# A dynamic 3x3 convolution: taps stored by output half, the middle row mixed by VectorE and ScalarE, row parts added by DMA

## The chip, the core and the metric

One core of one Trainium2 chip runs the whole program. The metric is the time of one execution on the device in microseconds (us). The engines are named as the profile names them: PE is TensorE, DVE is VectorE, ACT is ScalarE, POOL is GpSimd, SP is SyncE. POOL, SP and ACT also issue DMA transfers, each in the order of its own program.

## The reference

The input x has 16 samples of 256 channels and 56 x 56 points. Each sample is normed in 32 groups of 8 channels. A small attention takes the mean of every normed channel, multiplies by a 4 x 256 matrix, adds a bias and passes a sigmoid: four weights for each sample. With them four 3 x 3 weight tensors are mixed into one, the sample is convolved with it, and x is added.

```python
pooled = jnp.mean(x, axis=(2, 3))                  # x here is the normed sample
att = jax.nn.sigmoid(pooled @ att_w.T + att_b)     # [16, 4]
agg_w = jnp.einsum('nk,kocij->nocij', att, weight) # weight [4, 256, 256, 3, 3]
out = jax.vmap(conv_one)(x, agg_w)                 # 3x3, stride 1, padding 1
return x_in + out
```

## The kernel before

The 256 channels are two halves of 128 partitions (`c` of the input, `o` of the output), and the 56 rows two chunks of 28. Along the rows the convolution is done by a transform with 6 points for 4 output rows: DVE makes from the normed rows six transformed planes V (`v_single`, `v_pair`), and from the three tap rows six transformed taps U (`u_pair`, and `u_high` alone for points 0 and 5). Each plane is then split in a high and a low f16 part: ACT writes the high part (`v_high`, `u_high`), DVE subtracts it and writes the low part (`v_low`, `u_low`).

PE works in groups, `group(n, k, o)`: sample, slot `k` (0 to 5 are the six points of chunk 0 in the order 1, 3, 2, 4, 0, 5; 6 to 11 those of chunk 1) and output half. A group is 18 matmuls into one PSUM bank, 24 groups make a sample. The results go back to rows in several takes: ACT copies slots 0 and 1 to two row sums TA and TB (`take_first`) and slots 2 and 3 to the inner output rows in X (`take_pair`); DVE adds slots 2 and 3 to TA and TB (`take_other`), adds TA and TB to the inner rows in X (`add_rows`), and joins slots 4 and 5 with them to the outer rows (`take_edge`). A bank is free for its next group only when its takes are done.

The taps of a sample come from `mix_tile`: four small matmuls for each of 9 tiles of 512 columns, which ACT copies to G (`take_taps`). The weights are f32 at first and become pairs of f16, two tiles a sample, over the first five samples (`SPLIT`); a tile in pairs takes 12 matmuls.

X holds two samples. When a chunk's rows of one output half are ready, POOL adds the input by an accumulating DMA (`add_input`, L1382), SP stores the chunk (L402) and, when the store is done, loads the same chunk of the sample after next into its place (L399). ACT takes the statistics of the next sample from its rows as they arrive (`sums`, `squares`), DVE makes group mean and variance from them in a chain of small instructions (`channel_stats`, `group_shift`, `group_variance`, `norm_scale`), ACT norms the rows in place (`norm`), and the attention follows.

All engines run lists that are written out by hand for the first sample and repeat for the others (`epoch`). An engine takes its list strictly in order: an instruction that waits holds up all behind it. POOL's list of a sample is one all-reduce for the attention (`weigh`) and the four `add_input`.

Of the kernel before, what the change touches and what calls it, by code (L numbers as in the profile page):

```python
# [25 lines left out]
WG = CT * KS * TAPS  # L26
# [9 lines left out]
ATT_SCALE = 2048.0  # L36
W_TOP = 2.0 ** 14
# [30 lines left out]
]  # L71
E_LATER = [
# [28 lines left out]
V_HI_SECOND = [
    (0, 2), (0, 1), (0, 3), (0, 4), (0, 0), (0, 5), (1, 2), (1, 1), (1, 3), (1, 4), (1, 5), (1, 0)
]
V_HI_LATER = [
    (0, 1), (0, 2), (0, 3), (0, 4), (0, 0), (0, 5), (1, 2), (1, 1), (1, 3), (1, 4), (1, 5), (1, 0)
]
V_HI = (V_HI_FIRST, V_HI_SECOND, V_HI_LATER)
U_HI_FIRST = [
    (0, 1), (0, 2), (1, 1), (1, 2), (1, 5), (1, 3), (0, 5), (0, 0), (1, 4), (1, 0), (0, 3), (0, 4)
]  # L110
U_HI_LATER = [
    (0, 1), (0, 2), (1, 1), (1, 2), (1, 3), (1, 0), (1, 5), (0, 3), (1, 4), (0, 5), (0, 0), (0, 4)
]
U_HI = (U_HI_FIRST, U_HI_LATER)
TAKES_ACT_FIRST = [
    (0, 0), (0, 1), (1, 1), (1, 0), (3, 1), (2, 0), (3, 0), (2, 1), (6, 0), (7, 0), (6, 1), (8, 0), (7, 1),
    (8, 1), (9, 0), (9, 1)
]
TAKES_ACT_LATER = [
    (0, 1), (0, 0), (1, 0), (1, 1), (2, 0), (2, 1), (3, 0), (3, 1), (6, 0), (6, 1), (7, 0), (7, 1), (8, 1),  # L120
    (8, 0), (9, 0), (9, 1)
]
TAKES_ACT = (TAKES_ACT_FIRST, TAKES_ACT_LATER)
TAKES_DVE_FIRST = [
    ("other", 2, 0), ("other", 2, 1), ("other", 3, 0), ("other", 3, 1), ("edge", 4, 0), ("edge", 4, 1),
    ("edge", 5, 0), ("rows", 3, 0), ("edge", 5, 1), ("rows", 3, 1), ("other", 8, 1), ("other", 9, 0),
    ("other", 8, 0), ("rows", 9, 0), ("other", 9, 1), ("edge", 10, 1), ("edge", 11, 0), ("rows", 9, 1),
    ("edge", 10, 0), ("edge", 11, 1)
]
TAKES_DVE_LATER = [  # L130
    ("other", 2, 0), ("other", 2, 1), ("other", 3, 0), ("other", 3, 1), ("edge", 4, 1), ("edge", 4, 0),
    ("edge", 5, 0), ("rows", 3, 1), ("edge", 5, 1), ("rows", 3, 0), ("other", 8, 1), ("other", 8, 0),
    ("other", 9, 0), ("rows", 9, 0), ("other", 9, 1), ("edge", 10, 0), ("edge", 10, 1), ("rows", 9, 1),
    ("edge", 11, 0), ("edge", 11, 1)
]
TAKES_DVE = (TAKES_DVE_FIRST, TAKES_DVE_LATER)
GROUP_ORDER_FIRST = [
    (0, 0), (2, 0), (0, 1), (1, 0), (1, 1), (2, 1), (3, 1), (3, 0), (4, 0), (4, 1), (5, 1), (6, 0), (5, 0),
    (6, 1), (7, 0), (8, 0), (7, 1), (8, 1), (9, 0), (9, 1), (10, 1), (10, 0), (11, 0), (11, 1)
]  # L140
GROUP_ORDER_LATER = [
    (0, 0), (0, 1), (1, 0), (1, 1), (2, 1), (2, 0), (3, 0), (3, 1), (4, 0), (4, 1), (5, 0), (5, 1), (6, 1),
    (6, 0), (7, 0), (7, 1), (8, 0), (8, 1), (9, 0), (9, 1), (10, 0), (10, 1), (11, 0), (11, 1)
]
GROUP_ORDER = (GROUP_ORDER_FIRST, GROUP_ORDER_LATER)
SUMS_FIRST = [
    ("x", 0, 0), ("sq", 0, 0), ("x", 0, 1), ("sq", 0, 1), ("sq", 1, 1), ("x", 1, 1), ("x", 1, 0), ("sq", 1,
    0)
]
SUMS_LATER = [  # L150
    ("x", 0, 0), ("sq", 0, 0), ("x", 0, 1), ("sq", 0, 1), ("x", 1, 0), ("sq", 1, 0), ("x", 1, 1), ("sq", 1,
    1)
]
SUMS = (SUMS_FIRST, SUMS_LATER)
TAKES_DVE_LAST = [
    ("other", 2, 0), ("other", 2, 1), ("other", 3, 0), ("other", 3, 1), ("edge", 4, 1), ("edge", 4, 0),
    ("edge", 5, 0), ("rows", 3, 1), ("edge", 5, 1), ("rows", 3, 0), ("other", 8, 1), ("other", 8, 0),
    ("other", 9, 0), ("other", 9, 1), ("rows", 9, 0), ("rows", 9, 1), ("edge", 10, 0), ("edge", 10, 1),
    ("edge", 11, 0), ("edge", 11, 1)
]  # L160

MAXED = [1, 4, 6]

SPLIT = ((8, 7), (6, 5), (4, 3), (2, 1), (0,))
NE, NV, NU = len(E_LATER), len(V_LO_LATER), len(U_LO_LATER)
NA, ND, NS = len(TAKES_ACT_LATER), len(TAKES_DVE_LATER), len(SUMS_LATER)
EB = 4

PART = 512
FULL, REST = divmod(WG, PART)  # L170
assert CT == 2 and CT * REST == PART and NE % EB == 0
MIX_BANKS = 3
TAKES = CT * FULL + 1
TILE_TAKES = (FULL + 1, TAKES)

SLAB = JT * PART


def conv_kernel(nc, x_cols, x_flat, w, att_wt, att_b, out_flat):
    with ExitStack() as ctx:  # L180
        def sb(name, shape, dt):
            return ctx.enter_context(nc.sbuf_tensor(name, shape, dt))

        def sem(name):
            return ctx.enter_context(nc.semaphore(name))

# [1261 lines left out]
```

## Time and profile before

| what | value |
|---|---|
| median of 3 runs | 1294.76 us (1293.24 to 1295.53) |
| span of the profiled execution | 1293.8 us |
| PE busy | 1257.1 us (97%) |
| DVE busy | 1182.8 us (91%) |
| ACT busy | 952.0 us (74%) |
| POOL busy | 73.5 us (6%) |

The profiled execution is one of its own, and its span, from the first to the last instruction, is what the sums are made against; it lies 1.0 us under the median of the runs. Busy time counts instructions at work, not waits, and a share over the whole span says nothing about which engine was waited for in a stretch.

### The profile page before, as it was taken

The numbers are of one execution on the slowest core, as the hardware profiler recorded it, in microseconds if no ns is written. First come the engines' busy times: TensorE is split into PE (matmuls) and PEld (weight loads), VectorE is DVE, ScalarE is ACT, GpSimd is POOL, SyncE is SP. The second block draws the span as 40 slices with busy tenths as digits, with TensorE's granted clock in tenths as the row PEclk, the third lists the DMA queues.
The fourth block names the chain that finished last, engine by engine and source line by source line (L and its number), as shares of the span: only waits on it lengthen the run. The fifth ranks groups of instructions, "written<-read, shape, count | busy, mean of one in ns | idle before, by whom it ended". The sixth has DMA issues, their size and how long they took to land.

```text
span 1293.8 us, 22659 instructions
## 1 busy us (share of the span) xinstructions
PE 1257.1 (97%) x8612; PEld 724.6 (56%) x8612; DVE 1182.8 (91%) x1791; ACT 952.0 (74%) x1540; POOL 73.5 (6%) x99
## 2 busy tenths in 40 slices
PE   2899999999999999999999999999999999999999
PEld 0455555555555555555555555555555555555555
DVE  6999999999999998989989898998989999898993
ACT  4986796977968687786868778777786868768531
POOL 0000000000000000000000000000000000000000
PEclk9999999999999999999999999999999999999999
DMA  9315645457454545535355553545535355553345
GB/s 379 127 66 154 184 109 141 159 151 218 107 133 126 148 135 154 153 76 140 96 150 154 130 133 92 132 129 154 153 76 145 95 149 151 154 126 81 92 110 146
DMA packets 31212, 178.15 MB, mean 138 GB/s; under 512 B 3712, under 2 KB 4224, under 8 KB 28800
## 3 DMA queue, kind: packets, MB, share of 16 engines
q1 hardware_dynamic: 20880, 117.49, 24.6%
q0 software_dynamic: 8928, 49.78, 22.7%
q10 hardware_dynamic: 1296, 9.44, 1.7%
q8 instruction: 69, 1.13, 0.4%
q14 instruction: 39, 0.32, 0.1%
HBM read 115.87 MB, written 51.38 MB: 129 GB/s over the span
## 4 chain that ended last, share of the span: by engine, by line
PE 70%; DVE 11%; ACT 8%; DMA 5%; issue 5%; SPq 0%; DVEq 0%; ACTq 0%; POOL 0%
PE pM L503 56%; PE pS L503 8%; PE pG L474 6%; DMA X<-x_cols_dram 3%; DMA X<-x_flat_dram 3%; ACT X L1105 2%; DVE E L663 2%; ACT Vs L1047 1%; DVE T L626 1%; DVE Us L676 1%; DVE Vs L681 1%; DVE T L657 1%; DVE E L649 1%; ACT unused L1136 1%; DVE X L792 1%
## 5 line engine op out<-in xcount | busy, mean ns | idle before, releaser
L503 PE MATMUL pM<-Vs,Us 128*128 128x385 f16 (+1 forms) x6048 | 1008.7, 328 | 4.7 <-DVE Us L676 2.3
L503 PEld LDWEIGHTS pM<-Vs,Us 128*128 128x128 f16 x6048 | 590.3, 98 | 416.2 <-issue 13.3
L1047 ACT CAST Vs<-E 128x784 f16<-128x784 f32 x192 | 159.0, 842 | 129.8 <-PE pM L503 52.2
L626 DVE SCALAR_TENSOR_TENSOR T<-X 128x784 f32<-128x784 f32 x192 | 180.3, 967 | 17.6 <-ACT X L1105 16.2
L681 DVE TENSOR_TENSOR Vs<-E,Vs 128x784 f16<-128x784 f32 x192 | 182.5, 968 | 1.9 <-ACT Vs L1047 1.8
L1062 ACT ACTIVATE Us<-E 128x768 f16<-128x768 f32 x120 | 97.7, 838 | 91.1 <-DVE E L663 90.7
L503 PE MATMUL pS<-Vs,Us 128*128 128x385 f16 (+1 forms) x864 | 150.0, 328 | 0.7 <-ACT TA L1075 0.7
L474 PE MATMUL pG<-W,D 128*32 128x512 f16 (+1 forms) x1628 | 104.2, 411 | 28.1 <-DVE D L762 24.1
L649 DVE SCALAR_TENSOR_TENSOR E<-T 128x784 f32<-128x784 f32 x128 | 119.1, 972 | 2.2
L1136 ACT ACTIVATE unused<-X,small 128x784 int8<-128x784 f32 x120 | 113.8, 948 | 7.4
L663 DVE SCALAR_TENSOR_TENSOR E<-G,T 128x768 f32<-128x768 f32 x128 | 117.0, 955 | 2.2
L503 PEld LDWEIGHTS pS<-Vs,Us 128*128 128x128 f16 x864 | 84.4, 98 | 58.8 <-issue 1.5
L676 DVE SCALAR_TENSOR_TENSOR Us<-E,Us 128x768 f16<-128x768 f32 x120 | 111.8, 952 | 1.5
L1123 ACT ACTIVATE unused<-X 128x784 int8<-128x784 f32 x120 | 102.2, 852 | 14.0 <-DMA X<-x_cols_dram 11.5
L1105 ACT ACTIVATE X<-X,small 128x1624 f32<-128x1624 f32 x64 | 108.1, 1732 | 5.3 <-DVE small L741 5.2
L1382 POOL DMA_DIRECT2D X<-x_flat_dram x62 | 55.1, 888 | 684.6 <-DVE X L792 396.9
L1083 ACT ACTIVATE X<-pM,small 128x392 f32<-128x392 f32 x112 | 63.4, 580 | 37.2 <-PE pM L503 37.1
L474 PEld LDWEIGHTS pG<-W,D 128*32 128x32 f16 (+1 forms) x1628 | 42.9, 99 | 85.2 <-DVE D L762 24.1
L1099 ACT ACTIVATE G<-pG 128x512 f32<-128x512 f32 x144 | 83.0, 600 | 5.7 <-PE pG L474 2.5
L657 DVE SCALAR_TENSOR_TENSOR T<-G 128x768 f32<-128x768 f32 x64 | 61.0, 953 | 4.4 <-ACT G L1099 2.6
L626 DVE SCALAR_TENSOR_TENSOR E<-X,T 128x784 f32<-128x784 f32 x64 | 62.4, 975 | 2.2
L676 DVE SCALAR_TENSOR_TENSOR Us<-G,Us 128x768 f16<-128x768 f32 x60 | 55.8, 951 | 0.0
(89 smaller groups left out, 687.6 us busy)
## 6 DMA issues: line engine op xcount, KB each, us to landing
X<-x_cols_dram SPq DMA_DIRECT2D x64, 840.0 KB, 5.8
X<-x_flat_dram POOLq DMA_DIRECT2D x62, 784.0 KB, 8.0
out_dram<-X SPq DMA_DIRECT2D x62, 784.0 KB, 4.1
W<-w_dram SPq DMA_DIRECT2D x9, 1024.0 KB, 19.4
G<-W ACTq DMA_DIRECT2D x9, 1024.0 KB, 7.3
X<-x_flat_dram SPq DMA_DIRECT2D x2, 784.0 KB, 4.9
out_dram<-X SPq DMA_DIRECT2D x2, 392.0 KB, 3.3
out_dram<-X SPq DMA_DIRECT2D x4, 196.0 KB, 2.7
```

Source lines behind the costliest of these rows:

```text
L474: mm = pe.matmul(pG[CI * j:CI * (j + 1), m % MIX_BANKS, :], held, moved, start=(not a and not b), stop=(a != 0), tile_position=(0, CI * j))
L503: mm = pe.matmul(bank(k, o)[:, TR * first:TR * last], Us[:, j, a, c, o, kx, :], v_in(j, b, c, kx), start=(at < 2 and i == 0), stop=(i == 3 ...
L626: return dve.scalar_tensor_tensor(out=dst, in0=a, scalar=scale, in1=d, op0=ALU.mult, op1=ALU.add)
L649: dve.scalar_tensor_tensor(out=dst, in0=T2[:, :], scalar=POINT[j + m], in1=T1[:, :], op0=ALU.mult, op1=ALU.add).then_inc(e_ready, 1)
L663: dve.scalar_tensor_tensor(out=dst, in0=G[:, c, :, 1, :], scalar=scale, in1=halves(t), op0=ALU.mult, op1=last).then_inc(e_ready, 1)
L676: dve.scalar_tensor_tensor(out=u_flat(j, 1, c), in0=src, scalar=scale, in1=u_flat(j, 0, c), op0=ALU.mult, op1=ALU.subtract).then_inc(u_lo, 1)
L681: dve.tensor_tensor(v_out(j, 1), e_buf(n, ("V", chunk, j)), v_out(j, 0), ALU.subtract).then_inc(v_lo, 1)
L1047: act.copy(v_out(j, 0), e_buf(n, ("V", chunk, j))).then_inc(v_hi, 1)
L1062: act.activation(u_flat(j, 0, c), src, ACT.Copy, scale=scale).then_inc(u_hi, 1)
L1105: act.activation(y, y, ACT.Identity, bias=shift[:, c:c + 1], scale=rstd[:, c:c + 1]).then_inc(normed[chunk], 1)
L1123: act.activation(unread(), src, ACT.Copy, scale=1.0 / (H * W), accum_out=s1[:, c, 2 * chunk + h:2 * chunk + h + 1]).then_inc(sums_ready, 1)
L1136: act.activation(unread(), src, ACT.Square, bias=nk[:, c:c + 1], accum_out=s2[:, c, 2 * chunk + h:2 * chunk + h + 1]).then_inc(sums_ready, 1)
```

## The change

Taps. G and U are ordered by output half, and a group waits only for the taps of its own half. PE mixes only the tap rows 0 and 2, 6 tiles for 9; the middle row is made from weights that stay in f32 (`W_PART`): ACT multiplies the first of four (`begin_part`), DVE adds three more (`add_part`), for each half. `SPLIT` covers three samples for five. The scale of the weights is found for each half by itself at the start.

Rows. DVE's `add_rows` becomes a DMA from POOL that accumulates TA and TB, now side by side in one tile `TT`, on the inner rows in X (392 KB for one chunk and half; the last chunk of the last sample stays on DVE). [...] `take_first` and `add_input` wait for the rows that the DMA added.

Order. All lists are new. One `epoch` of the lists now begins elsewhere: PE's with slots 10 and 11 of sample n, then the mix of n+1 and slots 0 to 9 of n+1. The DVE instructions of statistics and of V and U are single steps that stand between others, and `sums` and `squares` stand at other places in ACT's list. Scratch results of the first sample's weight bound go to U in halves, and small tiles share one tile. At the start DVE norms one half of a chunk (`norm_too`), and 72 matmuls that kept PE's clock up (`keep_clock`) are gone.

The first piece is of the diff (new functions whole but for their waits on earlier results); the second is how the new lists run, of one sample, around what was moved.

```diff
-SPLIT = ((8, 7), (6, 5), (4, 3), (2, 1), (0,))
+SPLIT = ((5, 4), (3, 2), (1, 0))
+EDGES_SCALED_LATER = [
+    (0, 4, 0), (0, 5, 1), (0, 4, 1), (0, 5, 0), (0, 10, 0), (0, 11, 1), (0, 11, 0), (0, 10, 1)
+]
...
+            def add_rows(n, b, k, o):
+                chunk = k // NC
+                pool.wait_ge(dve_took, reached(TAKES_DVE, n, [("other", k - 1, o), ("other", k, o)]))
+                pool.dma_start(y_flat(b, chunk, o)[:, U:(M - 1) * U], TT[:, o, :, :].rearrange("p i u -> p (i u)"),
+                               accum_op=ALU.add).then_inc(rows_added[chunk][o], 16)
...
             def add_input(n, b, chunk, o):
 
                 k = NC * chunk
-                pool.wait_ge(dve_took, dve_count(n, [("rows", k + 3, o), ("edge", k + 4, o), ("edge", k + 5, o)]))
+                pool.wait_ge(rows_added[chunk][o], 16 * (n + 1))
+                pool.wait_ge(edge_scaled, reached(EDGES_SCALED, n, [(k + 4, o), (k + 5, o)]))
...
+            def add_part(n, o, k):
...
+                combine(taps(o, 1), W_PART[:, o, k, :], att4[:, k:k + 1], taps(o, 1)).then_inc(part_added, 1)
...
+            def begin_part(n, o):
...
+                act.activation(taps(o, 1), W_PART[:, o, 0, :], ACT.Copy, scale=att4[:, 0:1]).then_inc(part_begun, 1)
...
+            def scale_edge(n, b, k, o):
+                r, scale = (0, 1.0 / B2) if k % NC == 4 else (M - 1, A2)
+                y = out_rows(b, k // NC, o, r)
+                act.wait_ge(dve_took, reached(TAKES_DVE, n, [("edge", k, o)]))
+                act.mul(y, y, scale).then_inc(edge_scaled, 1)
...
             def take_first(n, k, o):
...
                 if k >= NC:
+                    act.wait_ge(dve_took, reached(TAKES_DVE, n, [("edge", edge, o)]))
+                    act.wait_ge(rows_added[0][o], 16 * (n + 1))
...
+                    act.wait_ge(rows_added[1][o], 16 * n)
```

POOL: `add_rows(n,3,0)`, `add_rows(n,3,1)`, `weigh(n+1)`, `add_input(n,0,0)`, `add_input(n,0,1)`, `add_rows(n,9,0)`, `add_rows(n,9,1)`, `add_input(n,1,0)`, `add_input(n,1,1)` (the arguments of `add_input` are chunk and half).

SP: as before, the two stores of a chunk, then the two loads into their places.

PE, slot_half: 10_0, mix 0, 2, 1, 11_0, mix 3, 4, 11_1, mix 5, 10_1, then of the next sample 0_0, 1_0, 2_0, 3_0, 1_1, 0_1, 3_1, 2_1, 4_0, 5_1, 4_1, 5_0, 6_0, 6_1, 7_0, 7_1, 8_0, 9_0, 8_1, 9_1.

ACT, with what stands between cut, from the end of one sample's slots to the end of the next's:

```python
                    v_high(n + 1, 0, 3)
                take_pair(n, b, 9, 1)
                if more:
                    begin_part(n + 1, 1)
                scale_edge(n, b, 4, 1)
                scale_edge(n, b, 5, 0)
...
                    take_first(n + 1, 0, 0)
...
                    take_first(n + 1, 1, 0)
                    scale_edge(n, b, 10, 1)
...
                take_pair(n, b, 2, 1)
                if more:
                    squares(n + 1, 1 - b, 1, 0)
                v_high(n, 1, 1)
                if more:
                    sums(n + 1, 1 - b, 1, 1)
...
                    sums(n + 1, 1 - b, 1, 0)
                    squares(n + 1, 1 - b, 1, 1)
                    off_squares(n + 1)
                v_high(n, 1, 3)
```

DVE, in the middle of a sample:

```python
                v_end(n, b, 1, 4)
                v_end(n, b, 1, 3)
                if more:
                    channel_mean(n + 1)
                    channel_total(n + 1)
                    turn_sums(n + 1, "turn")
                    add_eights(n + 1, "eights", "turn")
                take_edge(n, b, 4, 0)
                if more:
                    group_means(n + 1)
                    turn_means(n + 1)
                    own_variance(n + 1)
                    mean_offset(n + 1)
                take_edge(n, b, 5, 0)
                if more:
                    offset_square(n + 1)
                v_low(n, 1, 3)
```

## Rows read from the trace of the kernel before

**Rows 1.** The page: span, busy time of each engine, the chain's shares by line.

```profile
span 1293.8 us, 22659 instructions
...
PE 1257.1 (97%) x8612; PEld 724.6 (56%) x8612; DVE 1182.8 (91%) x1791; ACT 952.0 (74%) x1540; POOL 73.5 (6%) x99
...
PE pM L503 56%; PE pS L503 8%; PE pG L474 6%; DMA X<-x_cols_dram 3%; DMA X<-x_flat_dram 3%; ACT X L1105 2%; DVE E L663 2%; ACT Vs L1047 1%; DVE T L626 1%; DVE Us L676 1%; DVE Vs L681 1%; DVE T L657 1%; DVE E L649 1%; ACT unused L1136 1%; DVE X L792 1%
```

**Rows 2.** Windows, one steady period: busy of PE, PEld, DVE, ACT, POOL; PEclk, DMA share.

```profile
438.10:515.20 77.10, 77.10 (x542) 44.90 (x540) 71.41 (x110) 58.71 (x97) 4.63 (x5) 1.00 0.49 129
```

**Rows 3.** The chain that ended last, steady stretch: start, length, what.

```profile
500.98 5.94 PE pG L474 x108
...
578.11 5.94 PE pG L474 x108
```

**Rows 4.** Timeline of PE: start, length, instruction; first group, samples 0 and 8, end.

```profile
51.79 4.79 PE L503 MATMUL pM<-Vs,Us 128*128 128x392 f16 x18 [2.33 <-DVE Us L676]
...
116.64 9.06 PE L503 MATMUL pM<-Vs,Us 128*128 128x392 f16 x54
...
738.24 6.10 PE L503 MATMUL pM<-Vs,Us 128*128 128x392 f16 x36
...
1269.77 9.05 PE L503 MATMUL pM<-Vs,Us 128*128 128x392 f16 x54
```

**Rows 5.** Timeline of POOL: its DMA issues of one period, with the idle time ahead.

```profile
721.84 0.89 POOL L1382 DMA_DIRECT2D X<-x_flat_dram  x1 [3.45 <-DVE X L780]
729.16 0.89 POOL L1382 DMA_DIRECT2D X<-x_flat_dram  x1 [6.42 <-issue]
756.38 0.87 POOL L1382 DMA_DIRECT2D X<-x_flat_dram  x1 [26.33 <-DVE X L792]
763.44 0.89 POOL L1382 DMA_DIRECT2D X<-x_flat_dram  x1 [6.18 <-issue]
```

**Rows 6.** Waits of POOL in all: us in total, times, longest.

```profile
POOL X L1382 <- issue: 196.8, 31, 7.2
```

**Rows 7.** Timeline of SP: stores (L402) and loads (L399) of one chunk.

```profile
763.14 9.42 SPq L402 DMA_DIRECT2D out_dram<-X  x2
772.60 4.05 SPq L399 DMA_DIRECT2D X<-x_cols_dram  x2
```

**Rows 8.** DMA issues in 567.3:574.1 (with its queue), 763.4:772.5, 772.6:782.6, whole span.

```profile
q0 software_dynamic: 144, 0.80, 66.5%
X<-x_flat_dram POOLq DMA_DIRECT2D x1, 784.0 KB, 6.8
...
X<-x_flat_dram POOLq DMA_DIRECT2D x1, 784.0 KB, 8.8
...
X<-x_cols_dram SPq DMA_DIRECT2D x2, 840.0 KB, 5.1
...
out_dram<-X SPq DMA_DIRECT2D x4, 196.0 KB, 2.7
```

**Rows 9.** Timeline of ACT and DVE around the statistics of one sample.

```profile
778.44 0.86 ACT L1123 ACTIVATE unused<-X 128x784 int8<-128x784 f32 x1 [0.90 <-DMA X<-x_cols_dram]
...
782.51 0.57 ACT L1083 ACTIVATE X<-pM,small 128x392 f32<-128x392 f32 x1
...
787.16 0.16 DVE L703 TENSOR_REDUCE col<-s 128x2 f32<-128x8 f32 x1
```

**Rows 10.** Groups of instructions: count, busy us and mean ns, idle before.

```profile
L663 DVE SCALAR_TENSOR_TENSOR E<-G,T 128x768 f32<-128x768 f32 x128 | 117.0, 955 | 2.2
...
L1083 ACT ACTIVATE X<-pM,small 128x392 f32<-128x392 f32 x112 | 63.4, 580 | 37.2 <-PE pM L503 37.1
...
L792 DVE SCALAR_TENSOR_TENSOR X<-pM,small,TA 128x392 f32<-128x392 f32 x64 | 39.8, 621 | 4.9 <-PE pM L503 3.3
...
L780 DVE SCALAR_TENSOR_TENSOR X<-TB,X 128x392 f32<-128x392 f32 x64 | 35.8, 559 | 0.5
...
L895 DVE TENSOR_REDUCE small<-W 128x1 f32<-128x2048 f32 x3 | 6.8, 2278 | 0.0
```

More of the change, by code:

```diff
@@ new lines, in places @@
+def places(first, later, last=None, has=None):
+    order = []
+    for n in range(N):
+        now = last if last and n == N - 1 else later
+        for ahead, *item in (first if n == 0 else now):
+            sample = ahead if n == 0 else n + ahead
+            if sample < N and (has is None or has(sample, *item)):
+                order.append((sample, *item))
+    return {item: i + 1 for i, item in enumerate(order)}, order
+GROUPS_AT_FIRST = [
[5 rows of a table added]
+]
+GROUPS_AT_LATER = [
[3 rows of a table added]
+]
+GROUPS_AT = places(GROUPS_AT_FIRST, GROUPS_AT_LATER)
@@ L136 @@
[L136 to L144, printed above, removed]
@@ L1271, in epoch @@
-                take_pair(n, b, 9, 1)
-                if more:
-                    u_high(n + 1, 1, 1)
+                    norm(n + 1, 1 - b, 1, 1)
+                    scale_edge(n, b, 10, 0)
+                    v_high(n + 1, 0, 4)
+                    u_high(n + 1, 0, 1)
+                    take_taps(n + 1, 5)
+                    take_taps(n + 1, 4)
+                    u_high(n + 1, 0, 3)
+                    scale_edge(n, b, 11, 1)
+                    scale_edge(n, b, 11, 0)
+                    take_taps(n + 1, 3)
@@ L1314, in _ @@
[L1314 removed]
+            take_pair(0, 0, 3, 1)
+            take_pair(0, 0, 2, 0)
+            v_high(0, 0, 0)
             u_high(0, 1, 0)
[L1316 to L1317 removed]
+            take_pair(0, 0, 2, 1)
+            take_pair(0, 0, 3, 0)
             norm(0, 0, 1, 1)
[L1319 to L1324 removed]
@@ L1341, in _ @@
             norm(1, 1, 0, 1)
             v_high(0, 1, 4)
-            v_high(0, 1, 0)
-            w_high(0, 1)
-            norm(1, 1, 1, 0)
-            v_high(0, 1, 5)
             take_first(0, 6, 0)
             norm(1, 1, 0, 0)
+            w_high(0, 0)
+            take_first(0, 6, 1)
+            exponential(1)
             take_first(0, 7, 0)
-            take_first(0, 6, 1)
-            take_taps(1, 0)
+            v_high(0, 1, 5)
+            begin_part(1, 0)
             norm(1, 1, 1, 1)
-            take_taps(1, 1)
@@ L1354, in _ @@
-            take_taps(1, 2)
+            w_high(0, 1)
             take_pair(0, 0, 8, 0)
+            take_pair(0, 0, 9, 0)
+            v_high(0, 1, 0)
+            scale_edge(0, 0, 5, 0)
             take_first(0, 7, 1)
             v_high(1, 0, 2)
+            scale_edge(0, 0, 5, 1)
+            scale_edge(0, 0, 4, 0)
+            begin_part(1, 1)
+            take_pair(0, 0, 9, 1)
             v_high(1, 0, 1)
-            take_taps(1, 3)
-            take_taps(1, 4)
-            v_high(1, 0, 3)
@@ new lines, in _ @@
+            norm(1, 1, 1, 0)
+            scale_edge(0, 0, 4, 1)
+            v_high(1, 0, 4)
+            u_high(1, 0, 1)
+            u_high(1, 0, 3)
+            take_taps(1, 5)
+            u_high(1, 0, 0)
+            u_high(1, 0, 4)
+            scale_edge(0, 0, 11, 0)
+            take_taps(1, 4)
+            take_taps(1, 3)
+            take_first(1, 1, 0)
+            scale_edge(0, 0, 10, 1)
+            scale_edge(0, 0, 10, 0)
+            u_high(1, 0, 2)
+            u_high(1, 1, 0)
```

1699 lines of the change are left out of this document (1043 added, 656 removed), and 34 rows, old and new, of tables (E_FIRST, E_LATER, E_MADE_FIRST, E_MADE_LATER).

## The prediction

> **What bounds the kernel now.** I read the page first [rows 1]: PE is busy 97%, DVE 91%, and the chain that ended last is mostly groups of matmuls, with small shares for the transfers of x. Then one period by windows [rows 2]: PE 77.10 of 77.10 us, DVE 71.41, ACT 58.71, at full clock. The chain gives the period exactly: the mix of one sample starts at 500.98, the next at 578.11, 77.13 apart, and a mix takes 5.94 [rows 3]. So a group takes (77.13 - 5.94) / 24 = 2.966. In the steady stretch the end is set by PE alone, and a mix that PE does not do is worth its time, as long as nothing else needs more than PE does.
>
> What may need more is the way of the rows: edges, `add_input`, store, load, statistics, norm. For it I read POOL's queue. A pair of `add_input` is never out together: the second is issued 7.32 and 7.06 after the first, with an idle of over 6 us that no engine ends [rows 5], 31 times in the execution [rows 6]; SP's store, which waits for the first to land, goes 0.30 ahead of the second issue (763.14 and 763.44) [rows 5, 7]. POOL thus holds back one accumulating DMA until the one before has landed. Alone such a DMA takes 6.8 to landing, with a store beside it 8.8 [rows 8]. Before the change POOL had two of these at a time and long rests between the pairs.
>
> **The change part by part.** *Mix.* 6 tiles for 9: 5.94 x 6 / 9 = 3.96, PE saves 1.98 a sample. PE's floor is 24 x 2.966 + 3.96 = 75.1 a period.
>
> *DVE.* Six `add_part` of 768 columns, priced like the taps' combination (0.955, some 0.9 behind one another), add 5.4; eight row additions at 0.559 go, some 3.9 behind one another [rows 10]. With three small attention steps (about 0.5) DVE goes from 71.4 [rows 2] to some 73.4 of 75.1; what the small steps gain by standing between large ones, up to a microsecond, I leave out. It fits if its waits are under 2 us.
>
> *ACT.* Two `begin_part` and eight `scale_edge` (like the 392-column copy, 0.58 [rows 10]) less three `take_taps` of about 0.6: 58.7 + 4.6. Hidden under PE's groups, in ACT's rest of 12 us; without that cover it would be the 4.6.
>
> *Rows by DMA.* Now POOL has eight DMAs a sample, one at a time. I set 0 at the end of slot 9 of half 1 and follow the lists. `take_pair(9,1)`, `begin_part` and two `scale_edge` must pass before `add_input(0,0)` may go: 0.58 + 0.84 + 2 x 0.55 = 2.5. The bill from there:
>
> - `add_input(0,0)`, next issue after 7.2, `add_input(0,1)` with a store beside it 8.8 + 0.3 = 9.1 [rows 5, 8].
> - `add_rows(9,0)` and `(9,1)`. Before has no such transfer. In the 6.8 of an `add_input` alone its queue fills the 16 engines for 66.5%, 4.5 us, and 2.3 are fixed [rows 8]. Half the bytes: 2.3 + 2.25 + 0.3 = 4.85 from issue to next issue. Lower bound: 2.7, the quickest landing of any transfer (196 KB), + 0.3 = 3.0. Upper: 4.85 + 2.0, what a store beside cost the `add_input`, = 6.85. Loads and a store of chunk 0 fall in this time, so I take the bare price and half of that, for both together 10.7 (bounds 6.0 and 13.7).
> - `add_input(1,0)` to the landing of the second load of chunk 1: in before the issue is at 756.38, SP's second load is issued at the end of its row, 772.60 + 4.05, less the issue itself, some 776.2, and lands 4.4 later (5.1 is the mean of both, the first took 5.8 until ACT went on at 778.44) [rows 5, 7 to 9]: 24.3.
>
> Sum L = 2.5 + 7.2 + 9.1 + 10.7 + 24.3 = 53.8: then the last rows of the next sample are in place. Before, the same landing stood at 780.6 - 744.3 (the end of slot 9, 738.24 + 6.10 [rows 4]) = 36.3.
>
> *Statistics.* They do stand later: `channel_mean` was at 787.16 - 744.3 = 42.9 [rows 9]. In the new order it follows slot 5. PE reaches slot 7 at 15.8 (slots 10, 11 and the mix) + 14 x 2.966 = 57.3. Behind the load ACT has still `sums(1,1)`, `sums(1,0)`, `squares(1,1)`, three of four passes that took 782.51 - 778.44 = 4.07 for one half [rows 9]: 6.1. Then DVE runs mean, total, turn, eights, an edge (0.62 [rows 10]), four small steps, an edge, one more, and `v_low(1,3)`: some 3.7 with overlap. Only then may slot 7 of half 0 start: L + 9.9. The wait costs nothing up to L = 47.4; I expect 53.8, 6.4 late. Behind the waiting `sums` on ACT stand `v_high(1,3)`, `(1,4)` and `take_first(6,*)`; behind the waiting `channel_mean` on DVE the edges 4_0 and 5_0 and all later V planes: PE waits for both.
>
> The period is then L + 9.9 + six groups to the end of slot 9 (17.8) = 81.5. `take_first(0,0)` of the next sample is late too: it waits for `add_rows(9,0)`, 2.5 + 16.3 + 5 = 23.8 against slot 0's end at 18.8, and slot 2 behind it. That stall lies inside the same 81.5 and is not added.
>
> The Trainium skill, page "DMA: Bandwidth & Descriptors", section "Anatomy of one DMA — SWDGE (gpsimd) path", prices a DMA issued by GpSimd at about 2.0 us and its bytes over 436 GB/s; the trace does not agree for this accumulating one, 3.8 by the formula against 6.8 [rows 8]. With its 2.9 for the row transfer in place of mine L would be 49.5, the period 77.2.
>
> *Start and end.* First group at 51.79 [rows 4]. DVE gets two more maxima (2.28 each [rows 10]), six `add_part`, one norm; against it, a first group needs one half's taps and bound only. I take the start as equal. Slot 9 of sample 0 ended at 116.64 + two thirds of 9.06 = 122.7 [rows 4]; the mix of sample 1, at least 5.9, was ahead of it and is now behind: 116 (110 to 124). Sample 15 has no statistics to wait for: 75.1 and about 2 for the late `take_first`, 77. After the last slot 9 before has 1293.8 - 1278.8 = 15.0 [rows 1, 4]; now half 1 of slot 10 comes last and three edges follow it, 16.5. `w_high` and `w_low` run for fewer samples (nothing, hidden).
>
> Sum: 116 + 14 x 81.5 + 77 + 16.5 = 1350.5 of span, and 1.0 for the median of the runs over this span: 1351.5.
>
> **The rivals.** *PE sets the end, faster.* If POOL lets a row transfer go out beside an `add_input`, it costs little more than its data, 2 us or less for each, L stays at 47.4 or under, and the period is 75.1 to 76: 209.5 + 14 x 75.1 = 1261, to 1275. For it: rows need half the bytes. Against: the wait is the same 31 times of 31 [rows 6]. It decides at a period of 77.45, that is L = 49.8, 6.6 for both row transfers together; between 6.0 and 6.6 it is hardly faster, 1288 to 1294.
>
> *Row transfers of 3 us.* By the lower bound of the bill the period is 76.8 and the time 1286, a little faster. For it: nothing shows the price of such a transfer. Against: the same queue needs 6.8 for twice the bytes. By the price on the Trainium skill's page "DMA: Bandwidth & Descriptors" (same section) the time would be 1291; no row here shows it.
>
> *DVE becomes the bound.* 73.4 of work and 4 us of waits for taps, logits and late edges: 77.4, 1294, no change. For it: DVE is at 93% of its period now. Against: a late DVE waits less.
>
> *ACT's order adds.* With L late, norm, exponential and `v_high(n+1,0,3)` stand ahead of `take_pair(9,1)` on ACT, and the next bill starts later than 2.5. Some 2 us a period more: 1380.
>
> **How the numbers follow.** Forecast (POOL's row of DMAs, with or without ACT's 2 us) 0.70, its own range 1305 to 1395; faster by the first rival 0.14, by short transfers 0.06; DVE or balance at no change 0.10, of it half within 0.2% (2.6 us, about what a measurement of this kernel tells from none) and half above. So faster 0.20, same 0.07, slower 0.73. Range 1270 to 1400: it leaves out the best of the first rival and a tail of contention.
>
> **What would show it.** Right: in POOL's timeline eight issues a period, each after the landing of the one before; in the waits, ACT's statistics pass held by the x load for some 5 us a sample, DVE's reduction held by ACT, PE idle ahead of slot 7; the mix 81 to 82 apart, 72 matmuls in it. Wrong: mixes 75 to 76 apart, or row additions issued within 2 us of an `add_input`; or PE's stalls on U from DVE, which would be the third rival. The start is wrong if slot 9 of sample 0 ends outside 110 to 124.

## The result and the profile after

The changed kernel takes 1450.54 us, median of four runs (1442.90 to 1457.84), against 1295.14 for the kernel before on the same chip (1293.24 to 1295.56): a ratio of 1.1201, 95% interval 1.1160 to 1.1242. It is slower, as forecast, but by 12% where 4.4% was forecast, and the time lies outside the range. The profiled execution took 1457.84 with a span of 1456.1.

The page of the changed kernel: span, busy time, matmul groups with the idle time ahead of them.

```profile
span 1456.1 us, 21911 instructions
...
PE 1263.9 (87%) x8016; PEld 708.7 (49%) x8016; DVE 1175.4 (81%) x1819; ACT 974.9 (67%) x1593; POOL 129.0 (9%) x170
...
L734 PE MATMUL pM<-Vs,Us 128*128 128x385 f16 (+1 forms) x6048 | 1055.9, 337 | 141.0 <-ACT TT L1574 111.1
```

No engine is near its limit now; before, PE was at 97% [rows 1]. One steady period by windows (columns as in [rows 2]):

```profile
643.00:731.40 88.40, 79.42 (x505) 44.47 (x504) 70.70 (x111) 60.72 (x102) 7.53 (x9) 0.94 0.52 131
```

By this window the period is 88.4 us where before had 77.10, PE idles 9 us of it, and the granted clock, 1.00 before, is 0.94. Where PE idles, in its timeline (start, length, instruction, idle ahead and what ended it):

```profile
633.85 9.05 PE L734 MATMUL pM<-Vs,Us 128*128 128x392 f16 x54
642.74 3.12 PE L734 MATMUL pS<-Vs,Us 128*128 128x392 f16 x18
...
655.39 0.83 PE L705 MATMUL pG<-W,D 128*32 128x512 f16 x12
656.16 9.06 PE L734 MATMUL pM<-Vs,Us 128*128 128x392 f16 x54
671.84 31.51 PE L734 MATMUL pM<-Vs,Us 128*128 128x392 f16 x180 [6.63 <-ACT TT L1574]
...
711.80 7.77 PE L734 MATMUL pM<-Vs,Us 128*128 128x392 f16 x36 [2.24 <-DVE Vs L931]
719.40 3.12 PE L734 MATMUL pS<-Vs,Us 128*128 128x392 f16 x18
722.37 9.05 PE L734 MATMUL pM<-Vs,Us 128*128 128x392 f16 x54
731.25 3.13 PE L734 MATMUL pS<-Vs,Us 128*128 128x392 f16 x18
```

Slot 9 of half 1 ends at 642.9 and again at 731.4, 88.5 later. Between them are the two stalls that the prediction named, at slot 2 and at slot 7. Not every period has both. In the twelve that begin with the mixes of samples 3 to 14 slot 2 waits each time, 6.5 to 9.1 us. Slot 7 waits 2.2 us or more in six of them (periods of 88.5 to 92.8) and 0.6 or nothing in the other six (85.5 to 87.4). So two chains with the same beginning, one that ends at slot 2 and one that ends at slot 7, are nearly of one length here, and the later one sets the period.

POOL's issues of that period answer to [rows 5]:

```profile
646.77 0.92 POOL L1919 DMA_DIRECT2D X<-x_flat_dram  x1 [14.72 <-ACT X L1588]
653.84 0.88 POOL L1919 DMA_DIRECT2D X<-x_flat_dram  x1 [6.15 <-issue]
662.42 0.89 POOL L1911 DMA_DIRECT2D X<-TT  x1 [7.70 <-issue]
671.32 0.88 POOL L1911 DMA_DIRECT2D X<-TT  x1 [8.01 <-issue]
675.54 0.89 POOL L1919 DMA_DIRECT2D X<-x_flat_dram  x1 [3.34 <-issue]
683.26 0.88 POOL L1919 DMA_DIRECT2D X<-x_flat_dram  x1 [6.82 <-issue]
```

L1919 is `add_input`, L1911 `add_rows`: six accumulating DMAs in a row, each behind the one before. SP's stores and loads beside them (columns as in [rows 7]):

```profile
653.54 8.93 SPq L611 DMA_DIRECT2D out_dram<-X  x2
662.52 4.11 SPq L607 DMA_DIRECT2D X<-x_cols_dram  x2
682.96 8.95 SPq L611 DMA_DIRECT2D out_dram<-X  x2
691.96 4.90 SPq L607 DMA_DIRECT2D X<-x_cols_dram  x2
```

ACT is held first by the row transfer, then by the late load of x:

```profile
671.11 0.59 ACT L1574 ACTIVATE TT<-pM,small 128x392 f32<-128x392 f32 x1 [10.18 <-DMA X<-TT]
...
699.54 0.95 ACT L1653 ACTIVATE unused<-X,small 128x784 int8<-128x784 f32 x1 [6.50 <-DMA X<-x_cols_dram]
```

Over the whole execution, the waits (us in all, times, longest); POOL's held-back issues cost 196.8 before [rows 6], 532 now. PE waits 111.1 us for ACT's copies into TT, mostly at slot 2, and 21.7 for DVE's V planes, mostly at slot 7:

```profile
POOL X L1911 <- issue: 299.1, 44, 9.3
...
POOL X L1919 <- issue: 233.0, 42, 7.8
...
ACT TT L1574 <- DMA X<-TT: 156.8, 15, 12.7
...
PE pM L734 <- ACT TT L1574: 111.1, 18, 9.1
ACT unused L1653 <- DMA X<-x_cols_dram: 73.8, 14, 7.2
...
PE pM L734 <- DVE Vs L931: 21.7, 11, 4.3
```

The tail is longer too. After the last slot 9 (its end at 1430.4) the first input addition still has to come, held by ACT's scaling of an edge; the stores follow it:

```profile
1432.55 0.89 POOL L1919 DMA_DIRECT2D X<-x_flat_dram  x1 [25.73 <-ACT X L1588]
1439.75 0.88 POOL L1919 DMA_DIRECT2D X<-x_flat_dram  x1 [6.31 <-issue]
```

### The profile page after: what moved, and what is told of

It is laid out like the page before. It is cut to its first block and busy times, and to the rows that moved or that the text cites. A ratio compares the mean times of both kernels' runs of the same rounds, so it can differ in the third digit from the quotient of the medians.

```text
span 1456.1 us, 21911 instructions
## 1 busy us (share of the span) xinstructions
PE 1263.9 (87%) x8016; PEld 708.7 (49%) x8016; DVE 1175.4 (81%) x1819; ACT 974.9 (67%) x1593; POOL 129.0 (9%) x170
## 5 line engine op out<-in xcount | busy, mean ns | idle before, releaser
L734 PE MATMUL pM<-Vs,Us 128*128 128x385 f16 (+1 forms) x6048 | 1055.9, 337 | 141.0 <-ACT TT L1574 111.1
L734 PEld LDWEIGHTS pM<-Vs,Us 128*128 128x128 f16 x6048 | 598.9, 100 | 596.5 <-issue 190.0
L1574 ACT ACTIVATE TT<-pM,small 128x392 f32<-128x392 f32 x112 | 64.9, 579 | 191.7 <-DMA X<-TT 156.8
L1653 ACT ACTIVATE unused<-X,small 128x784 int8<-128x784 f32 x120 | 113.6, 947 | 77.3 <-DMA X<-x_cols_dram 73.8
L1640 ACT ACTIVATE unused<-X 128x784 int8<-128x784 f32 x120 | 102.5, 854 | 9.2 <-DMA X<-x_cols_dram 5.0
L705 PE MATMUL pG<-W,D 128*32 128x512 f16 (+1 forms) x1104 | 76.2, 410 | 31.9 <-DVE D L1121 31.9
L1911 POOL DMA_DIRECT2D X<-TT x62 | 54.7, 883 | 548.9 <-issue 299.1
L1919 POOL DMA_DIRECT2D X<-x_flat_dram x62 | 55.2, 891 | 489.0 <-ACT X L1588 256.0
L873 DVE SCALAR_TENSOR_TENSOR G<-W_PART,small,G 128x768 f32<-128x768 f32 x96 | 97.0, 1010 | 0.0
L1600 ACT ACTIVATE G<-pG 128x512 f32<-128x512 f32 x96 | 52.3, 591 | 38.4 <-PE pG L705 38.2
L873 DVE SCALAR_TENSOR_TENSOR TT<-pM,small,TT 128x392 f32<-128x392 f32 x112 | 69.4, 621 | 9.5 <-ACT X L1581 9.3
L873 DVE SCALAR_TENSOR_TENSOR X<-pM,small,TT 128x392 f32<-128x392 f32 x112 | 68.1, 616 | 9.0 <-PE pM L734 8.9
```

Source lines behind the costliest of these rows:

```text
L705: mm = pe.matmul(pG[CI * j:CI * (j + 1), m % MIX_BANKS, :], held, moved, start=(not a and not b), stop=(a != 0), tile_position=(0, CI * j))
L734: mm = pe.matmul(bank(k, o)[:, TR * first:TR * last], Us[:, o, j, a, c, kx, :], v_in(j, b, c, kx), start=(at < 2 and i == 0), stop=(i == 3 ...
L873: return dve.scalar_tensor_tensor(out=dst, in0=a, scalar=scale, in1=d, op0=ALU.mult, op1=ALU.add)
L1574: act.activation(dst, bank(k, o), ACT.Copy, scale=unscale(n, o, k % NC)).then_inc(act_took, 1)
L1640: act.activation(unread(), src, ACT.Copy, scale=1.0 / (H * W), accum_out=s1[:, c, 2 * chunk + h:2 * chunk + h + 1]).then_inc(sums_ready, 1)
L1653: act.activation(unread(), src, ACT.Square, bias=nk[:, c:c + 1], accum_out=s2[:, c, 2 * chunk + h:2 * chunk + h + 1]).then_inc(sums_ready, 1)
```

## The experiments

The theory: in each period POOL's row of transfers, then the load, then the statistics, then slot 7 make one chain (the bill), and its undersized terms are the whole error. The rivals: the stall at slot 2 counts by itself, the clock, or DVE. "Period" is taken from the last f16 mix of sample 1 to the last mix of sample 15, divided by 14; for the changed kernel it is (1360.41 - 126.33) / 14 = 88.15. One f32 mix of sample 1 comes still later, which makes every period in the table some 0.3 us too long, the same for all. Each time of e1 to e13 is of one run; the kernel before took 1293.33 to 1296.72 beside them. The trace of the changed kernel is of the slowest of its four runs, which differ by 14.9 us, that is 1.1 us in each of 14 periods; a difference of that size between two rows of the table says little.

| run | time, us | period, us |
|---|---|---|
| changed kernel | 1450.54 | 88.15 |
| e1 rows left out | 1327.58 | 79.34 |
| e2 a row addition first | 1434.77 | 87.02 |
| e3 edges earlier | 1372.34 | 82.86 |
| e4 transfers in halves | 1401.79 | 84.39 |
| e5 no late statistics | 1409.28 | 84.76 |
| e6 e1 and e5 | 1308.94 | 78.13 |
| e7 rows by GpSimd, e3 | 1323.64 | 79.04 |
| e8 e2, e3, e4 | 1345.77 | 80.95 |
| e9 chunk 1's rows by VectorE, e3 | 1277.42 | 76.13 |
| e10 e9, inputs in halves | 1273.28 | 75.90 |
| e11 chunk 1's rows by GpSimd, e3 | 1309.94 | 78.27 |
| e12 e11, inputs in halves | 1307.91 | 78.25 |
| e13 e9 without e3 | 1328.18 | 79.26 |

**e1, row additions left out.**

```diff
-                pool.dma_start(y_flat(b, chunk, o)[:, U:(M - 1) * U], TT[:, o, :, :].rearrange("p i u -> p (i u)"), accum_op=ALU.add)
-                    act.wait_ge(rows_added[1][o], 16 * n)
```

> The two row additions by DMA of each sample are left out, and with them the waits for them; the inner rows of the output then lack the outer taps' products. Chain theory: the changed kernel's period of 88.4 us is the bill of GpSimd's queue, then the late load, then the statistics; the two row transfers stand in it with 8.6 + 8.9 = 17.5 us. Without them the load lands 17.5 us earlier, which is more than the 88.4 - 75.1 = 13.3 us that TensorE leaves over, so TensorE sets the period: 75 to 77 us, and 1255 to 1285 us in all. Rival, VectorE's own work and the taps by halves set the period (VectorE is 81% busy): 84 us a period or more, 1390 us or above. Rival, the price of the rows lies in the stall of ScalarE's first mix alone (TensorE idle 6.6 us ahead of slot 2): 6.6 us a period, about 1355 us.

The period falls by 8.8 us, more than the slot 2 stall alone could give, less than the chain theory said. (The 17.5 us of that theory are too many: its 8.6 is the price of the input ahead of the row transfers, and the two row transfers take 13.1 from issue to issue.) Something else holds it at 79.3; POOL's inputs show what (chunk 0's, then chunk 1's):

```profile
677.19 0.91 POOL L1915 DMA_DIRECT2D X<-x_flat_dram  x1 [13.27 <-ACT X L1586]
684.43 0.87 POOL L1915 DMA_DIRECT2D X<-x_flat_dram  x1 [6.33 <-DVE TT L873]
693.05 0.88 POOL L1915 DMA_DIRECT2D X<-x_flat_dram  x1 [7.75 <-issue]
705.43 0.87 POOL L1915 DMA_DIRECT2D X<-x_flat_dram  x1 [11.49 <-issue]
```

With the rows gone, the first input of chunk 1 goes out at 693.05, together with SP's loads of chunk 0 (issued from 693.49), and now it is the one that is slow: 12.4 us to the next issue, where it took 7.7 in the changed kernel. e13 comes back to this.

**e2, a row addition ahead of the inputs.**

```diff
+                if more:
+                    add_rows(n, b, 9, 0)
                 add_input(n, b, 0, 0)
                 add_input(n, b, 0, 1)
                 if more:
-                    add_rows(n, b, 9, 0)
```

> The first row addition is issued ahead of the two input additions of chunk 0 in place of behind them; the number and size of the transfers is unchanged. ScalarE's first mix then waits some 15 us less for it, so the idle 6.6 us of TensorE ahead of slot 2 goes. Chain theory: the last of GpSimd's eight transfers, and so the late load and the statistics, come no earlier; what is won in front of slot 2 is lost again in front of slot 7; the period stays within 2 us of 88.4, and the time between 1420 and 1455 us. Rival, the two stalls add up: 6 us less a period, about 1365 us.

As the chain theory said: 87.02. In PE's timeline in a period slot 2 no longer waits (one run of 234 matmuls), and the idle time stands behind it:

```profile
652.94 38.91 PE L734 MATMUL pM<-Vs,Us 128*128 128x392 f16 x234
698.39 5.14 PE L734 MATMUL pS<-Vs,Us 128*128 128x392 f16 x18 [6.54 <-DVE Vs L931]
```

The 6.63 us ahead of slot 2 were inside the bill, not beside it; removing them gave 1.1 us a period, no more than the runs of the changed kernel differ. The chain to slot 7 sets the period then.

**e3, the edges scaled earlier** (`scale_edge` is ACT's multiplication of one outer row by its scale).

```diff
                 scale_edge(n, b, 4, 0)
                 scale_edge(n, b, 5, 1)
+                scale_edge(n, b, 4, 1)
+                scale_edge(n, b, 5, 0)
                 if more:
                     v_high(n + 1, 0, 2)
...
                     begin_part(n + 1, 1)
-                scale_edge(n, b, 4, 1)
-                scale_edge(n, b, 5, 0)
```

> ScalarE scales the two last edges of chunk 0's end right behind the two before them, ahead of the next sample's norms, so that GpSimd's first addition can start 2 to 4 us earlier; nothing else moves. Chain theory: each us that the first addition starts earlier comes off the period, 2 to 4 us, and off the tail as well (the last sample's additions stood 7 to 9 us later than the mix of their rows): 1385 to 1425 us. Rival, the load's lateness is not what sets the period (the stall at slot 2 is): under 1 us a period and the tail alone, 1435 to 1450 us.

1372.34, below the interval: POOL's first input goes at 690.86, 2.1 us ahead of the end of slot 9 (693.0) instead of 3.9 behind it. So the bill starts 6.0 earlier, and 5.3 come off the period. The rival that expected only the tail to gain is out.

**e4, each accumulating transfer in two halves of 64 partitions.**

```diff
-                pool.dma_start(y_flat(b, chunk, o), x_flat[n][:, o, chunk, :],
+                for h in range(2):
+                    ps = slice(P // 2 * h, P // 2 * (h + 1))
+                    pool.dma_start(y_flat(b, chunk, o)[ps], x_flat[n][ps, o, chunk, :],
```

> Each accumulating transfer of GpSimd is issued as two of 64 partitions each, the same bytes in all. The theory that a transfer is held back until the descriptors of the one before have left (GpSimd idle 7 to 9 us ahead of each issue): halves are issued at half the distance, the first half moves while the second's descriptors are written, and the late load lands as early or up to 5 us earlier: 1380 to 1450 us. Rival, each issue has a fixed price of its own of 2 us or more, which is paid once more for each transfer: six more on the bill in front of the load, 12 us a period, 1600 us or above. In both, only the chain through the load makes the time move at all.

84.39, in the first theory's interval. In POOL's timeline three halves go out one behind another, and only the fourth waits. The third row is SP's store, which waits for both halves of the first input:

```profile
709.72 2.55 POOL L1923 DMA_DIRECT2D X<-x_flat_dram  x3 [13.44 <-ACT X L1588]
717.99 0.80 POOL L1923 DMA_DIRECT2D X<-x_flat_dram  x1 [5.72 <-issue]
...
717.74 7.39 SPq L611 DMA_DIRECT2D out_dram<-X  x2
```

The fourth goes out 0.25 us after the second has landed (717.74 to 717.99), while the third is still on its way (it lands at 719.7). So POOL does wait for a landing, but not always for that of the transfer directly before. In the whole run at most three halves are out at a time, and in the changed kernel never two of its 124 whole transfers. The limit is not one of bytes: three halves of an input are 1176 KB, while two whole row transfers, 784 KB, never go out together. What it is counted in was not measured. Both kernels are built with `dynamic_dma_scratch_size=512`; whether another value lets more go out was not tried.

**e5, the statistics of chunk 1 from chunk 0's rows.**

```diff
-                return [own_rows(b, chunk, c, W // 2 * h, W // 2 * (h + 1)) for h in range(2)]
+                return [own_rows(b, 0, c, W // 2 * h, W // 2 * (h + 1)) for h in range(2)]
```

> The sums and squares of chunk 1 read the rows of chunk 0, which have long landed, so ScalarE's statistics no longer wait for the late load; the norm of chunk 1 waits for its own load. The statistics of chunk 1 are then those of other data; all transfers and additions stay. Chain theory: the stall ahead of slot 7 goes, the one ahead of slot 2 (the first row addition holds ScalarE's first mix, TensorE idle 6.6 us) stays, and the clock stays lower for less long: a period of 82 to 85 us, 1365 to 1410 us. Rival, the two stalls replace each other (what is gained at slot 7 is lost at slot 2, as the row addition of the next period waits for GpSimd's queue): a period within 2 us of 88.2, over 1425 us.

84.76 as the chain theory said: with the link to slot 7 cut, the row addition's stall at slot 2 sets the period alone, as PE's timeline shows:

```profile
651.62 31.54 PE L734 MATMUL pM<-Vs,Us 128*128 128x392 f16 x180 [7.87 <-ACT TT L1574]
```

**e6, e1's and e5's edits together.**

> The row additions left out, as in the run without them, and the statistics of chunk 1 taken from the rows of chunk 0 besides. Without row additions the period was still 79.3 us against TensorE's 75.1 of work. Theory that the rest is the load's chain through the statistics (ScalarE waited 12.6 + 7.2 us in three periods for the two loads): the period falls to 76 to 78 us, 1280 to 1305 us. Rival, VectorE's order and its 70.8 us of work in the period keep TensorE waiting whatever the loads do: 79 us again, 1320 to 1330 us.

1308.94 lies between the two intervals: the late statistics of chunk 1 were still 1.2 us of e1's period. What holds the rest can be read in e6's trace. Its statistics still wait for the loads of chunk 0, and in ACT's list `take_first`, which PE needs, stands behind them: the second load of chunk 0 lands at 538.98, ACT's sum starts at 539.05, its copy to TT at 540.99, and PE's next group, released by that, at 541.70. The same passes of ACT with their idle time, here (L1640) and in e9 (L1649), where the loads come earlier:

```profile
L1640 ACT ACTIVATE unused<-X 128x784 int8<-128x784 f32 x120 | 102.7, 856 | 60.4 <-DMA X<-x_cols_dram 36.7
...
L1649 ACT ACTIVATE unused<-X 128x784 int8<-128x784 f32 x120 | 102.5, 854 | 7.3 <-DMA X<-x_cols_dram 3.2
```

**e7, rows added by GpSimd's own instruction, edges earlier.**

```diff
-                pool.dma_start(y_flat(b, chunk, o)[:, U:(M - 1) * U], TT[:, o, :, :].rearrange("p i u -> p (i u)"), accum_op=ALU.add)
+                y = y_flat(b, chunk, o)[:, U:(M - 1) * U]
+                pool.tensor_tensor(y, TT[:, o, :, :].rearrange("p i u -> p (i u)"), y, ALU.add)
```

> The rows are added by GpSimd's own addition of 128x672 f32 in place of its DMA, and ScalarE scales chunk 0's last two edges earlier, as in the run with that alone (period 82.9 us, 1372 us). Theory that the price is the transfers held back one behind the other in the queue, 8.6 to 8.9 us each: a GpSimd addition takes 1 to 3 us, two of them before the late load, so that it lands some 11 us earlier; the period falls to 78 to 80 us as without rows, 1315 to 1335 us. Rival, GpSimd and VectorE get in each other's way, and VectorE, with 71 us of work in the period, slows by over 10%: 83 us or more, 1375 us or above.

1323.64, in the first interval (the added rows are 128x784, not 672). The rival is right in kind but not in size: DVE's busy time is 1259.9 us against 1174.0 in e3, and one of its groups, which reads two tensors, takes 1242 ns where it took 951 in e3:

```profile
L1912 POOL TENSOR_TENSOR X<-TT,X 128x784 f32<-128x784 f32 x62 | 175.6, 2848 | 435.5 <-DVE TT L873 320.9 <-DVE X L873 74.0 <-issue 40.6
...
L913 DVE SCALAR_TENSOR_TENSOR E<-G,T 128x768 f32<-128x768 f32 x128 | 155.3, 1242 | 0.0
```

The Trainium skill, page "SBUF — State Buffer", section "SBUF: two separate sides", says that GpSimd and a VectorE instruction with two SBUF inputs take turns on one pair of ports, for a whole instruction each; this trace agrees: of the 128 instructions of that group 29 ran beside a GpSimd addition and took 2242 ns in the mean, the other 99 took 949.

**e8, e2, e3 and e4 together.**

> Three edits that each took something off are put together: the edges scaled earlier (5.3 us off the period alone), the first row addition at the head of the queue (1.1 alone), and each transfer in two halves (3.8 alone). Chain theory: what the three take off is the same bill in front of the late load, and the floor is the 79.3 us without row additions: 79 to 81 us, 1320 to 1350 us. Rival, the first row addition now waits for its own rows (VectorE writes them last) and holds all transfers behind it: 83 us or above, 1375 us or more.

1345.77, in the first interval; the edits do not add up (1.1 + 5.3 + 3.8 would be 10.2, the period fell by 7.2).

**e9, chunk 1's rows by VectorE, edges earlier.**

```diff
+                y = y_flat(b, 1, o)[:, U:(M - 1) * U]
+                dve.tensor_tensor(y, TT[:, o, :, :].rearrange("p i u -> p (i u)"), y, ALU.add).then_inc(rows_added[1][o], 1)
...
-                    add_rows(n, b, 9, 0)
-                    add_rows(n, b, 9, 1)
                     add_input(n, b, 1, 0)
```

> The rows of chunk 1, the two transfers that stand between the inputs in GpSimd's queue, are added by VectorE in place of a transfer (two additions of 128x784, 0.97 us each a sample, behind the take that finishes the rows); the rows of chunk 0 stay with the transfers; the edges are scaled earlier. Theory that only the place of the two transfers in the bill mattered: 13.1 us come off the bill in front of the late load at 1.9 us of VectorE's time, and the period is that of the run with GpSimd's own additions or less, 77.5 to 79 us: 1300 to 1325 us. Rival, VectorE has no room left (70.8 us of work and some 7 us in waits for ScalarE): 80 to 82 us a period, 1335 to 1365 us.

1277.42: better than either, and under the kernel before. From sample 5 on the period is 75.63. A window of it (columns as in [rows 2]) shows PE busy all the time at full clock:

```profile
510.20:585.80 75.60, 75.60 (x509) 43.64 (x508) 72.20 (x112) 60.73 (x101) 5.75 (x7) 1.00 0.55 142
```

The two additions cost DVE 1.9 us a period and nothing of the time:

```profile
L1143 DVE TENSOR_TENSOR X<-TT,X 128x784 f32<-128x784 f32 x30 | 29.3, 975 | 1.0
```

PE sets the end, as in the prediction's first rival, but not by that rival's reason (a row transfer beside an input): two of the four row transfers of a sample are gone, and the bill starts earlier. That DVE's order alone held e1 at 79.3 is refuted: here DVE has more work.

**e10, e9 with each input in halves.**

> As the run with chunk 1's rows on VectorE, and each input addition issued in two halves besides. Theory: with the two row transfers gone the load is early enough, so halves take nothing more off: within 5 us of that run. Rival, the input additions still set the load: 2 to 4 us off the period, 30 to 50 us less than that run.

1273.28, 4.1 us less than e9, with the same 75.63 a period from sample 5 on: the transfers no longer set the period.

**e11 and e12, chunk 1's rows by GpSimd, edges earlier; e12 with the inputs in halves besides.**

```diff
+                if chunk:
+                    pool.tensor_tensor(y, t, y, ALU.add).then_inc(rows_added[chunk][o], 1)
```

> The rows of chunk 1 alone are added by GpSimd's own addition, those of chunk 0 stay with the transfers; the edges are scaled earlier. With both chunks on GpSimd VectorE's busy time had grown by 86 us over the kernel, which would be its instructions beside GpSimd's; with one chunk half of that, and the bill is as short: 78 to 79 us a period, 1310 to 1325 us. Rival, GpSimd's addition, which needs 3 us or more where a transfer's issue needs 0.9, delays the chunk 1 inputs as much as it saves: 79 us or above, 1325 us or more.

> As the run with chunk 1's rows on GpSimd, and each input addition in two halves besides. If what is left over TensorE's 75.1 us is still the late load, 1 to 3 us a period less than that run, 1285 to 1310 us; if it is VectorE's and ScalarE's order, within 5 us of that run.

1309.94, just under its interval, and 1307.91. The shorter transfers of e12 give nothing, so the load is not late; PE waits for DVE's planes, as this row of e11 shows once a period, and DVE's group of e7 is at 1205 ns:

```profile
608.39 33.03 PE L734 MATMUL pM<-Vs,Us 128*128 128x392 f16 x198 [1.71 <-DVE Vs L931]
```

Between e9 and e11 only the engine that adds two rows a period differs, and it costs 32.5 us. In e11, 27 of the 128 instructions of that DVE group ran beside a GpSimd addition and took 2157 ns in the mean, the others 950.

**e13, chunk 1's rows by VectorE and nothing else.**

> Chunk 1's rows on VectorE and nothing else; ScalarE scales the edges where the change put them. Earlier edges took 5.3 us off the period while the row transfers stood in the bill. Theory that the bill now has slack: without the rows it is 13.1 us shorter than 58.6 + 10.3 + 19.6 = 88.4, so 75.3 us, which is just TensorE's 75.6: the period is 75.6 to 77 us, and 1277 to 1300 us in all, the tail 9 us later as well. Rival, earlier edges take their 5 us off here too, so without them 80 to 81 us a period: 1340 to 1360 us.

1328.18, between the two. POOL's inputs of one period again:

```profile
675.16 0.91 POOL L1928 DMA_DIRECT2D X<-x_flat_dram  x1 [13.39 <-ACT X L1597]
682.30 0.89 POOL L1928 DMA_DIRECT2D X<-x_flat_dram  x1 [6.24 <-issue]
690.88 0.87 POOL L1928 DMA_DIRECT2D X<-x_flat_dram  x1 [7.69 <-ACT X L1597]
704.24 0.87 POOL L1928 DMA_DIRECT2D X<-x_flat_dram  x1 [12.49 <-issue]
```

My 75.3 left out that the transfer behind chunk 0's second input meets SP's loads of chunk 0 (issued from 691.28). In the changed kernel that was a row transfer, here it is chunk 1's first input: 13.4 us to the next issue instead of 7.7. Of 13.1 us taken off the bill 5.6 come back. From the last issue to slot 7 it is the same as in the changed kernel (704.24 to 732.57 is 28.3; 683.26 to 711.80 is 28.5), and 88.5 - 13.1 + 5.6, less 1.7 for six groups at full clock, is 79.3; this period took 79.6. The place of the edges counts as well: it is all that differs between e13 and e9, and is worth 51 us.

**e14, e10's kernel against the kernel before.**

> The kernel with chunk 1's rows on VectorE, earlier edges and halved input transfers, timed in rounds against the kernel before: a steady period of 75.6 us, TensorE's own work, where the kernel before had 77.1. 1270 to 1278 us, a ratio of 0.981 to 0.987 to before. If a single look had deceived, as the theory that VectorE has no room would have it, 1290 us or more.

1274.61 (1274.30 to 1274.92, four runs) against 1295.93 (1293.73 to 1296.72, seven runs): ratio 0.9838, interval 0.9822 to 0.9855. The change without its two row transfers in the middle of the queue, and with the two edges ahead and the inputs in halves, beats the kernel before by 1.6%.

## Why the prediction was right or wrong

**The bound and the mechanism** held in the main. POOL's row of transfers became the chain that sets the period (e1, e3, e4 and e9 each move it), ACT's statistics wait for the load 5.3 us a sample (73.8 / 14, forecast some 5), and PE idles ahead of slot 7. Two parts were not right as they stood. The stall ahead of slot 2 "lies inside the same 81.5 and is not added": e2 shows that it is not added, but the chain to it is late too (`take_first(0,0)` starts at 671.11 - 642.9 = 28.2, forecast 23.8), sets half of the periods, and keeps 84.76 when the link to slot 7 is cut (e5). And POOL holds a transfer back until an earlier one has landed, which with halves is not the one directly before (e4).

**The bill** is the step that failed, by the sizes of its terms: 81.5 us a period forecast, 88.5 measured, with four of the five terms too short. The profiled span is 1456.1, forecast 1350.5. The start came 5.1 us earlier (slot 9 of sample 0 ends at 110.9, forecast 116), 14 periods (to the end of slot 9 of sample 14, at 1347.9) are 6.9 us longer each, 96 in all, the last period 5.5 longer and the tail 9.2. By terms, in the period shown above:

| term, us | forecast | measured |
|---|---|---|
| end of slot 9 to `add_input(0,0)` | 2.5 | 3.9 |
| `add_input(0,0)` and `(0,1)` | 16.3 | 15.6 |
| the two row transfers | 10.7 | 13.1 |
| `add_input(1,0)` to slot 7 | 34.2 | 36.3 |
| slot 7 to the end of slot 9 | 17.8 | 19.6 |
| period | 81.5 | 88.5 |

*The row transfers* are the largest miss, 2.4 of 7.0 us. Nearly alone one takes 4.2 us to the next issue (671.32 to 675.54), less than the 4.85 of the forecast. The other stands beside a store and the loads of chunk 0 and takes 8.9 (662.42 to 671.32), above my upper bound of 6.85, which had been read from a store beside an input. The two together, 13.1, are still inside the 13.7 that the prediction allowed for both, so this term alone would not have left the range. e1 and e13 show that the surcharge belongs to the place: whichever transfer stands behind chunk 0's second input pays it. That the price of a transfer beside loads lay outside the rows I used could be seen: no row of before had one. The Trainium skill, page "DMA: Bandwidth & Descriptors", section "Queues, rings and completion order", has each DMA engine take turns between the queues that have work for it; the rows fit that, with 4.2 us against 8.9 for the same bytes, but do not show the turns themselves.

*From `add_input(1,0)` to slot 7* 2.1 us more passed. The second load of chunk 1 landed 25.9 after that issue (at 701.4, forecast 24.3), and slot 7 started 10.4 behind the landing (forecast 9.9). The first of the two loads took 7.4 to land, forecast 5.8; why is not shown.

*The start of the bill* was the rival "ACT's order adds", here 1.4 us rather than 2; e3 shows that the edges' place had more in it, 5.3 us a period that the forecast took as given.

*The six groups to the end of slot 9* were priced at full clock. Windows around the two stalls show the granted clock (column behind POOL's):

```profile
665.20:671.80 6.60, 0.02 (x1) 0.00 (x0) 0.36 (x1) 0.69 (x2) 0.48 (x1) 0.75 1.01 312
671.84:675.20 3.36, 3.36 (x11) 1.60 (x12) 1.27 (x2) 3.36 (x5) 0.36 (x1) 0.50 0.71 148
675.20:678.60 3.40, 3.40 (x22) 1.98 (x20) 3.00 (x4) 3.37 (x7) 0.89 (x1) 0.97 0.48 57
...
711.80:715.10 3.30, 3.30 (x14) 1.75 (x15) 3.27 (x9) 1.67 (x3) 0.00 (x0) 0.67 0.02 5
715.10:718.40 3.30, 3.30 (x18) 1.77 (x16) 3.27 (x7) 3.13 (x5) 0.00 (x0) 0.81 0.00 0
```

After 6.6 idle us PE runs at 0.50, the 1.2 GHz level, for some 3.4 us, and after the second stall part of the time: two groups take 7.77 where they take 6.10 at full clock. In this period the first loss lies before the load lands and costs nothing, and the second is 1.7 us of it. In a period that the chain to slot 2 sets, the first is the one that counts.

*The tail* was taken as three edges behind the last slot. The first input addition of the last sample waits for edges that ACT scales behind `take_pair(9,1)`: 25.7 us from the end of slot 9 to the end, against 16.5.

**Off the path**, DVE was forecast at 73.4 a period and measured 70.7, ACT at 63.3 and measured 60.7. The rival "DVE becomes the bound" is out: e9 runs at PE's pace with 72.2. PE's floor, forecast 75.1, is 75.6.

**The range** ended at 1400; its upper side took the terms one at a time (the row transfers at 13.7, or ACT's 2 us). Here four terms were longer together, 7.0 us a period with the shorter one taken off, times 14. Two small slips of the forecast change nothing: with 6.0 us for both row transfers the time is 1286, as its second rival says, and not the 1288 of its first; and half of the 0.10 for no change makes 0.05 for the same time and 0.75 for slower, not 0.07 and 0.73.

## What to carry to other kernels

When a step is moved to a queue that holds its transfers back, write out the whole row with what each transfer stands beside, and price the worst neighbour, not the quiet one; the time of a period-long chain multiplies every such microsecond. Ask first whether an engine that is 93% busy can do the small step off the path: here 1.9 us of VectorE replaced 13.1 us of queue, though only with the edges moved ahead as well did the kernel become faster than before (e9 against e13). What a stall costs is read with its neighbours: removing the larger of two, 6.6 us a period, gave 1.1 (e2).

## What the runs showed of the hardware that was not expected

Three half transfers (64 partitions each) go out of POOL within 2.55 us where a second whole one is held back for 6 us or more, and the limit is not one of bytes (e4). An accumulating transfer of 784 KB takes 7.1 us to the next issue in the quiet and 13.4 beside a store and two loads (e13), one of 392 KB 4.2 and 8.9 (changed kernel). GpSimd's additions of 128x784 took 2.85 us in the mean and lengthened one group of VectorE's from 951 to 1242 ns (e7).
